# Second matrix of the feed-forward part: tiles 2 and 3 one after the other in every layer, their weights loaded once for each

**Profile.** How to read it: one execution, slowest core, us unless ns; L and a number is a source line. 1 busy time by engine, 2 the same in 40 slices (tenths; PEclk the granted TensorE clock), 3 DMA queues, 4 the chain that set the end, 5 groups by cost and what they waited for, 6 DMA issues and landing times.

```text
span 6505.9 us, 84060 instructions; the slowest of 8 cores (6487.5 to 6505.9 us)
## 1 busy us (share of the span) xinstructions
PE 6039.2 (93%) x28968; PEld 2728.4 (42%) x28968; DVE 2653.3 (41%) x3641; ACT 3074.4 (47%) x4312; POOL 916.8 (14%) x1701
## 2 busy tenths in 40 slices
PE   6999999999999999999999999999999999967877
PEld 2444444443444444444444444444444444434433
DVE  5633355316622463325521562246332561241124
ACT  5744366336734474426633673447542763442220
POOL 0112111211121101211122111210221111100000
PEclk9999999999999999999999999999999999978888
DMA  4379637884579537963688457962898435758899
GB/s 89 56 122 139 101 65 101 128 131 67 78 116 141 89 55 116 143 107 65 94 127 127 71 80 115 132 95 49 120 137 114 62 54 86 146 144 288 287 334 331
DMA packets 281738, 797.44 MB, mean 123 GB/s; under 512 B 34032, under 2 KB 42608, under 8 KB 275056
## 3 DMA queue, kind: packets, MB, share of 16 engines
q0 software_dynamic: 201360, 545.63, 56.3%
q1 hardware_dynamic: 79968, 246.43, 11.6%
HBM read 1322.12 MB, written 216.66 MB: 237 GB/s over the span
## 4 chain that ended last, share of the span: by engine, by line
PE 71%; DVE 9%; ACT 8%; DMA 6%; issue 6%; SPq 0%; ACTq 0%; DVEq 0%
PE pb L396 71%; DMA h<-ewb 3%; DMA stream<-ewb 2%; DVE stream L1228 2%; DVE stream L1224 1%; DVE stream L1365 1%; ACT h L984 1%; ACT yb L1061 1%; ACT xb L941 1%; ACT L930 1%; DMA xb<-ximg 1%; ACT rstd L930 1%; DVE h L1352 1%; DVE h L1334 0%; ACT h L1037 0%
## 5 line engine op out<-in xcount | busy, mean ns | idle before, releaser
L396 PE MATMUL pb<-xb,ring 128*128 128x512 bf16 x14336 | 3158.9, 382 | 158.7 <-DVE h L1334 51.2
L396 PE MATMUL pb<-h,ring 128*128 128x512 bf16 (+1 forms) x10752 | 2318.1, 383 | 85.0 <-DMA h<-ewb 47.7
L396 PEld LDWEIGHTS pb<-xb,ring 128*128 128x128 bf16 x14336 | 1400.0, 98 | 1905.4 <-issue 267.1
L396 PEld LDWEIGHTS pb<-h,ring 128*128 128x128 bf16 (+1 forms) x10752 | 1033.2, 99 | 1344.8 <-issue 134.6
L652 POOL DMA_DIRECT2D ring<-wblk x1312 | 728.0, 559 | 4787.2 <-PE pb L396 4718.4
L1365 DVE TENSOR_TENSOR stream<-stream,yb 128x1024 f32<-128x1024 f32 x256 | 313.3, 1224 | 2238.9 <-ACT yb L1061 2238.8
L1050 ACT ACTIVATE h<-pb,bias 128x512 bf16<-128x512 f32 x1024 | 695.2, 685 | 613.7 <-PE pb L396 607.5
L1061 ACT ACTIVATE yb<-pb,bias 128x512 f32<-128x512 f32 x512 | 346.4, 683 | 1325.3 <-PE pb L396 1324.7
L941 ACT ACTIVATE xb<-stream,bias 128x512 bf16<-128x512 f32 x480 | 385.9, 808 | 169.1 <-DVE stream L1228 169.1
L1228 DVE TENSOR_TENSOR stream<-stream,mrstd 128x2048 f32<-128x2048 f32 x136 | 311.4, 2290 | 12.4 <-DVE stream L1365 5.8
L1224 DVE TENSOR_TENSOR stream<-stream,rstd 128x2048 f32<-128x2048 f32 x136 | 310.6, 2284 | 0.8
(11 more groups left out here) (128 smaller groups left out, 2891.2 us busy)
## 6 DMA issues: line engine op xcount, KB each, us to landing
ring<-wblk POOLq DMA_DIRECT2D x1312, 256.0 KB, 7.5
ewb<-ewblk POOLq DMA_DIRECT2D x384, 512.0 KB, 10.3
stream<-ewb SPq DMA_DIRECT2D x192, 512.0 KB, 9.5
h<-ewb SPq DMA_DIRECT2D x192, 512.0 KB, 8.9
stream<-ximg SPq DMA_DIRECT2D x4, 2048.0 KB, 24.9
y<-stream SPq DMA_DIRECT2D x8, 1024.0 KB, 9.1
xb<-ximg SPq DMA_DIRECT2D x3, 2048.0 KB, 17.2
yb<-seimg SPq DMA_DIRECT2D x4, 1024.0 KB, 32.0
```

Source lines behind the costliest of these rows:

```text
L396: return te.matmul(out, w, x, start=start, stop=stop, skip_group_check=True)
```

**Starting point.**

| what | us |
|---|---|
| timed, median of 3 runs | 7312.18 (6569.28 to 7323.49) |
| the profiled execution, its own time | 6507.43 |
| its span, slowest core | 6505.9 (cores 6487.5 to 6505.9) |
| TensorE busy | 6039.2 (93%) |
| ScalarE busy | 3074.4 (47%) |
| VectorE busy | 2653.3 (41%) |
| GpSimd busy (issuing of DMAs) | 916.8 (14%) |
| GpSimd's DMA queue, share of 16 DMA engines | 56.3% (545.63 MB written) |

**Computes.**

```python
# x: (8, 2048, 1024); 8 layers, weights in float32, D = 1024, F = 4096
for i in range(8):
    residual = x
    Q  = elu1(x @ Wq[i] + bq[i]);  Kf = elu1(x @ Wk[i] + bk[i]);  V = x @ Wv[i] + bv[i]
    KV = sum(Kf * V, tokens);  sumK = sum(Kf, tokens)
    att = Q * KV / (Q * sumK + 1e-6)
    x = layer_norm(gelu(att @ Wo[i] + bo[i]) + residual)
    residual = x
    h = gelu(x @ W1[i] + b1[i])             # 1024 -> 4096
    h = gelu(h @ W2[i] + b2[i])             # 4096 -> 1024, the stage that is changed
    x = layer_norm(h + residual)
# then soft mixture of experts: 16 experts, 64 slots each, and the last residual sum
```

**Modification.** The order of the W2 units of tiles 2 and 3 becomes all chunks of tile 2, then all chunks of tile 3, in every layer (it was so in the last one alone). The list of weight blocks holds the 32 blocks of W2 two times for these tiles, and TensorE waits for each block anew. The layer norm's bookkeeping (the order of pairs, of sums and of buffers) follows the order of the units. The outputs, the matmuls and the arithmetic stay.

```diff
 DOWN = ([(c, t) for c in range(DC) for t in (0, 1)],
-        [(c, t) for c in range(6) for t in (2, 3)] + [(6, 2), (7, 2), (6, 3), (7, 3)],
         [(c, t) for t in (2, 3) for c in range(DC)])
...
-        for c, t in DOWN[2 if i == NSUB - 1 and g == 1 else g]:
+        for c, t in DOWN[g]:
             yield "d", i, c, t
...
-        for tiles in (((2,), (3,)) if i == NSUB - 1 and g == 1 else (both,)):
+        for tiles in (((2,), (3,)) if g == 1 else (both,)):
             for c in range(DC):
                 for q in range(4):
                     yield ("d", i, tiles[0], c, q), 64 + 4 * c + q, [("d", i, c, t) for t in tiles]
...
@@ pair_no
     if n > 0 and n % 2 == 0:
-        return 4 * tile_no(n, t - t % 2) + 2 * p + t % 2
+        return 2 * p + t + 4 * tile_no(n, 0) if t < 2 else 4 * tile_no(n, t) + p
     return 4 * tile_no(n, t) + p
...
@@ add_no
-    return 18 * (n // 2 - 1) + 6 + 6 * (t // 2) + 2 * (p - 1) + t % 2
+    return 18 * (n // 2 - 1) + 6 + (2 * (p - 1) + t if t < 2 else 3 * t + p - 1)
...
@@ pe_layers
-                        alone = i == NSUB - 1 and t >= 2
+                        alone = t >= 2
                         w = block((kind, i, t if alone else t - t % 2, c, q), alone or t % 2 == 0)
...
@@ dve_add
-            if n % 2 and p > 1:
+            if (n % 2 or t >= 2) and p > 1:
                 ve.wait_ge(v_ss, k)
```

**After the run.** The kernel now needs 4.9% more time.

The changed kernel is slower: the ratio of its time to that of the kernel before is 1.0487, 95% interval 1.0442 to 1.0532. Its five runs took 6894.33 to 7608.86 us with a median of 7020.12; three of them had a lower granted clock on the cores of one die, so the undisturbed ones, 6894.33 and 6897.18, are what is compared. The ratio sets them against 6569.28 and 6582.13 us of the kernel before. That kernel took less elsewhere: 6507.43 us in its profiled execution, 6511.95 and 6507.03 us at its fastest beside the two sets of experiments. The spans of the cores of after lie between 6852.7 and 6895.6 us.

What follows compares the result with a forecast made beforehand. The prediction took TensorE to bound the kernel where the change acts, with the DMA engines full there too. It summed 6507 + 294 (stall) - 35 (earlier layer norm) + 35 (empty ring) to near 6800 us, range 6650 to 6920.

Steps and rivals of the forecast that it cites:

- TensorE bounds before, the transfers after: W2 of tiles 2 and 3, seven layers: 111 us of matmuls before, 153 us set by block loads after.
- the two stretches: Two windows of 55 us, read as W1 and W2: TensorE busy all 55.00 us, DMA at 144 and 138 GB/s.
- The ceiling of 140 GB/s: DMA rate taken for weight blocks mixed with expert casts; a block with its casts, 0.41 MB, then takes 2.94 us.
- The length of the stage, 153 us: W2 of tiles 2 and 3: 52 of 64 blocks loaded within it at 2.94 us each, against 111 us of matmuls.
- 52 x 0.41: Data to load within W2 of tiles 2 and 3: 52 blocks, each bringing 0.41 MB with its share of casts.
- 42 us a layer: Stall of TensorE in W2 of tiles 2 and 3: 153 us of loads against 111 us of matmuls.
- 294: Forecast loss in us over seven layers from the stall in W2 of tiles 2 and 3, all on TensorE.
- The seam between two layers: Next K/V/Q stage: earlier layer norm gives 5 us a layer, 35 in all; empty ring takes perhaps 5 us a layer.
- The way to the other side: Queue gives 165 GB/s with casts: stall 19 us, seam returns 10, time 6570 us; chance of within 2% 0.13.
- The stretch with a share of 0.89 for 146 GB/s: The last layer's single-tile stage before the change: weight blocks alone in the queue, TensorE busy all the time.
- The time and the range: Whole kernel: 6800 us beside the profiled 6507 us, range 6650 to 6920; chance of slower by over 2% 0.84.

**Why the prediction was right in its direction and too small in its size.**

- **The main cause, as measured.** The second load of the 32 blocks meets the expert casts in one stage, and together they are more than the DMA side delivers, so in seven layers the stage lasts 165 us in the mean instead of 110.6. Shown from four sides: the reload alone, with the units in their old order, took 6914 us; the changed kernel with no casts beside the blocks of this stage took 6507.5 us, ratio 1.000 to before; with half of them it took 6652 us; and with all casts but half of the stage's matmuls left out it still took 6881 us.
- **TensorE bounds before, the transfers after: right.** The forecast took the stage from a TensorE-bound 111 us to a transfer-bound length. In the changed kernel the DMA share of the stage is 1.02, TensorE waits 293.9 us for weight blocks in all, and with half of the stage's matmuls left out the stage is 3 us shorter. One reading under this step was off: the two stretches in which the forecast found TensorE busy throughout and the DMA engines full, at shares of 1.00 and 1.03, lie in W1, just ahead of the changed stage (the first also takes in the end of W2 of tiles 0 and 1). The stage itself had a share of 0.87 at 116 GB/s. The Trainium skill, "DMA: Bandwidth & Descriptors", section "SWDGE vs HWDGE vs iDMA", says that a cast during the transfer is done only by transfers issued from GpSimd; by that, weights and expert casts both go out from there, and the trace agrees: the 1536 blocks and 384 casts make up 604.0 of the 604.36 MB on q0 software_dynamic.
- **The ceiling of 140 GB/s, read from W1: right for this mix.** In the changed stage 139 GB/s moved (seventh layer, slowest core).
- **The length of the stage, 153 us: too short; this is the step that failed.** The forecast took all twelve slots of the ring as full when the stage begins, so that 52 of its 64 blocks had to be loaded within it. Twelve blocks were issued by then, but only 9 or 10 had landed. In the 138 us ahead of the stage a block took 7.1 us to land (the row below) while one was used every 3.46 us, so two were in flight. Hence 54 or 55 blocks of the stage landed within it, and with them 15 or 16 casts: in the mean 22.3 MB where the forecast had 52 x 0.41 = 21.3. At 140 GB/s these alone take 159 us. In all, 139 GB/s over 165 us, 22.9 MB moved in the stage; most of what is left is in the next layer's blocks, which take up the slots that come free, and one of which lands before the stage ends. Instead of 42 us a layer the loss was 55 in the mean and 54.5 to 60.7 on the slowest core, 396 us in seven layers instead of 294.

```profile
ring<-wblk POOLq DMA_DIRECT2D x42, 256.0 KB, 7.1
```

- **The sum of waits hit 294 by accident.** The changed kernel's ring waits are 293.9 us, the number forecast for the loss. But the loss has a second part, the 126 us by which the matmuls became slower, and other waits fell by some 30 us. The granted clock is 0.92 in the stage against 1.00 before: of these 165 us, 138 are at 2.4 GHz and 27, in pieces, at 1.2 GHz, all of them after TensorE had begun to wait for blocks. It is hardly an extra cost: in the run with half of the matmuls the clock was 0.72 and the stage 162 us. A wait total alone understates a stage that is bound by transfers, because a slow matmul hides part of the wait.
- **The seam between two layers, 5 us a layer given by tile 2's earlier layer norm and 5 taken by a ring that is empty when K/V/Q begins: both too large, the net nearly right.** TensorE's waits there fell from 14.0 to 12.1 us, K/V/Q with Wo got 1.9 us shorter, and the empty ring cost 0.2 us. The new order and the reload together took 17 us less than the reload in the old order, where 35 were forecast for the order.
- **The way to the other side, within 2% if the queue gave 165 GB/s with casts too: it did not.** By the bytes that landed, in the mean of the cores, the stage ran at 136 GB/s with casts; blocks alone, with half of the matmuls left out, ran at 159. The stretch with a share of 0.89 for 146 GB/s that this hope rested on had no casts in it, and a cast costs three times its written bytes in DRAM traffic, a weight block two times.
- **The time and the range.** 6800 us were forecast beside a profiled execution of 6507 us, and the profiled execution after took 6897: 390 us more, where 293 were forecast. That lies in the range of 6650 to 6920. The median of the five timed runs, 7020 us, lies outside it: the runs spread from 6894 to 7609 us, and the sum had no term for that.

**What to carry to other kernels.**

Before weights are loaded twice, add up the stage that gets them, not the span: here the queue was busy 57% of the span and over 100% of the stage, and the 59 MB more cost 6%. What shares the queue and can wait is worth moving first: the same loads cost nothing measurable once the casts ran in other stages. And count a ring by what has landed when the stage begins, not by its slots: slots less landing time over time per block, both from the stretch just ahead. Here that is 12 - 7.1 / 3.46, about 10; in the kernel before, where the W1 stage ahead had a landing time of 12.0 us in the seventh layer, it gives 8.5, and 8 had landed in the mean.

**What the runs showed of the hardware.**

With 8 cores at work, the stage's DRAM traffic came to 316 to 326 GB/s per core in the mean, with 15, 8 or no casts in the stage. A block counts there with the 0.524 MB of float32 that are read: the 224 blocks more raised what was read by 117.4 MB and what was written to DRAM by nothing (before, then after):

```profile
HBM read 1322.12 MB, written 216.66 MB: 237 GB/s over the span
...
HBM read 1439.56 MB, written 216.66 MB: 240 GB/s over the span
```

The Trainium skill, "HBM Reference", section "Specifications (TRN2)", gives about 358 GB/s as a core's share when both cores of a pair stream. These runs reach about 0.9 of it, and the measurement decides for this kernel. Whether DRAM or the DMA engines set the limit, which show a share of 1.00 to 1.04 at the same time, was not told apart.

Neighbouring cores do not share evenly. In the run with blocks alone in the stage and half of its matmuls left out the spans were these:

```profile
core 0: 6411.7 us, clock 0.962
core 1: 6324.7 us, clock 0.965
core 2: 6334.7 us, clock 0.967
core 3: 6380.4 us, clock 0.967
core 4: 6395.6 us, clock 0.967
core 5: 6305.4 us, clock 0.966
core 6: 6420.0 us, clock 0.961
core 7: 6320.8 us, clock 0.966
```

Each pair (0 and 1, 2 and 3, ...) has a slow and a fast core, 46 to 99 us apart, while the four pair means lie within 20 us (6350.5 to 6370.4). The stage took 94 to 95 us on the slow cores and 85 to 86 on the fast ones. In the changed kernel and in the reload in the old order each pair has a slow and a fast core too, 13 to 41 us apart in the two best runs of each, and which of the two is slow changes from run to run. The Trainium skill, "HBM Reference", section "Specifications (TRN2)", has the two cores of a pair share one memory's bandwidth; the spans agree with that, but no run here shows what it is that the pair shares. The slowest core sets the time, so a kernel bound by its transfers pays for the uneven share as well.
